# Six instead of eight batches of sums on VectorE in the first chunk of a field-interaction kernel

### What does this kernel compute?

```python
# B = 2048 samples, 40 fields, 64 elements, float32
e = jnp.stack([tbl_0[ids[:, 0]], ..., tbl_39[ids[:, 39]]], axis=1)
p = e[:, rowidx]                                 # 780 pairs (i < j)
q = e[:, colidx]
z = jnp.einsum('bie,fie,bif->bi', p, param, q)
h = jnp.concatenate([z, dense_ctx], axis=1)      # 796
h = jnp.maximum(h @ W_top1 + b_top1, 0.0)        # 512
h = jnp.maximum(h @ W_top2 + b_top2, 0.0)        # 256
y = h @ W_top3
```

### What was edited?

In the first chunk VectorE sums the samples batches 3, 7, 10, 13, 16 and 19 and ScalarE the other sixteen; in the other chunks the lists are as they were. The lists now hold pairs of chunk and batch, and what is derived from them (the order of the reductions, the numbers of the buffers, the counts that are waited for) follows.

```diff
-DVE_SUMS = [1, 4, 7, 9, 12, 15, 18, 20]
-ACT_SUMS = [i for i in range(NS) if i not in DVE_SUMS]
+DVE_SUMS = []
+ACT_SUMS = []
+for _c, _i in product(range(NCH), range(NS)):
+    _dve = [1, 4, 7, 9, 12, 15, 18, 20] if _c else [3, 7, 10, 13, 16, 19]
+    (DVE_SUMS if _i in _dve else ACT_SUMS).append((_c, _i))
...
-    if _kind == "samples" and _x in DVE_SUMS:
+    if _kind == "samples" and (_c, _x) in DVE_SUMS:
         _waiting.append((_c, _x, _u % BATCH))
...
-for _c in range(NCH):
-    for _i in ACT_SUMS:
-        for _t in range(BATCH):
-            _at = max(_at + 3, 4 * (NB * _c + AT["samples", _i] + 1) + 2 * _t + SLACK)
-            ACT_AT.setdefault(_at // 4, []).append((_c, _i, _t))
+for (_c, _i), _t in product(ACT_SUMS, range(BATCH)):
+    _at = max(_at + 3, 4 * (NB * _c + AT["samples", _i] + 1) + 2 * _t + SLACK)
+    ACT_AT.setdefault(_at // 4, []).append((_c, _i, _t))
...
         def sampled(c, i, t):
-            by = DVE_SUMS if i in DVE_SUMS else ACT_SUMS
-            return BT * (len(by) * c + by.index(i)) + t
+            by = DVE_SUMS if (c, i) in DVE_SUMS else ACT_SUMS
+            return BT * by.index((c, i)) + t
 
         def group_end(c, by, g):
-            return BT * (len(by) * c + sum(1 for i in by if i < PER_GROUP * (g + 1)))
+            return BT * sum(1 for x in by if x < (c, PER_GROUP * (g + 1)))
...
-                    if x in ACT_SUMS:
+                    if (c, x) in ACT_SUMS:
```

### What did one profiled run look like?

How to read it: one execution, slowest core, us unless ns; L and a number is a source line. 1 busy time by engine, 2 the same in 40 slices (tenths; PEclk the granted TensorE clock), 3 DMA queues, 4 the chain that set the end, 5 groups by cost and what they waited for, 6 DMA issues and landing times.

```text
span 1246.5 us, 21605 instructions
## 1 busy us (share of the span) xinstructions
PE 1174.0 (94%) x5664; PEld 420.1 (34%) x5664; DVE 1059.0 (85%) x932; ACT 936.4 (75%) x7305; POOL 604.6 (49%) x646
## 2 busy tenths in 40 slices
PE   1459999999999999999999999999999999999989
PEld 0123333333333333333333333333333333333323
DVE  0239999999998889898999889899999888899980
ACT  0027988899857976899759786989867887689871
POOL 6776676666664546766224446667406443000000
PEclk9879999999999999999999999999999999999999
DMA  4122323332232222232222222232213222111100
GB/s 140 42 42 67 77 75 74 74 75 73 71 76 59 64 60 64 67 77 67 61 61 60 60 60 65 66 79 74 68 44 75 58 60 56 43 51 44 52 9 1
DMA packets 50547, 77.66 MB, mean 62 GB/s; under 512 B 14004, under 2 KB 14260, under 8 KB 50296
## 3 DMA queue, kind: packets, MB, share of 16 engines
q1 hardware_dynamic: 29936, 55.26, 15.0%
q0 software_dynamic: 20480, 21.01, 9.4%
q10 hardware_dynamic: 8, 0.01, 0.0%
HBM read 76.22 MB, written 0.01 MB: 61 GB/s over the span
## 4 chain that ended last, share of the span: by engine, by line
PE 78%; DVE 10%; issue 6%; POOL 4%; DMA 2%; ACT 0%; DVEq 0%; POOLq 0%
PE ring L550 27%; PE ring L556 22%; PE z_ps L569 14%; PE aux L488 6%; DVE prod L478 4%; POOL kept L356 4%; PE aux L520 3%; DVE sums L448 2%; PE ring L488 2%; PE aux L495 2%; DVE dve_prod L478 2%; DMA kept<-tbl,idx 2%; DVE act_prod L478 2%; PE aux L502 1%; PE ring L495 1%
## 5 line engine op out<-in xcount | busy, mean ns | idle before, releaser
L403 ACT ACTIVATE act_prod<-act_prod 128x64 f32<-128x64 f32 x3584 | 856.7, 244 | 73.5 <-DVE act_prod L478 72.1
L403 ACT ACTIVATION_READ_ACCUMULATOR act_prod<-act_prod 128x1 f32 x3584 | 684.0, 191 | 0.0
L478 DVE TENSOR_TENSOR prod<-ring,emb 128x1024 f32<-128x1024 f32 x448 | 517.8, 1216 | 104.5 <-PE ring L551 103.8
L356 POOL DMA_INDIRECT stage<-tbl,idx x384 | 362.3, 943 | 326.3 <-PE aux L520 183.1
L550 PE MATMUL ring<-emb,raw 64*128 64x512 f32 x896 | 442.9, 618 | 14.5 <-issue 4.7
L551 PE MATMUL ring<-emb,raw 64*128 64x512 f32 x896 | 443.1, 618 | 0.0
L556 PE MATMUL ring<-raw,emb 64*128 64x512 f32 x704 | 362.9, 621 | 1.7
L557 PE MATMUL ring<-raw,emb 64*128 64x512 f32 x704 | 363.2, 622 | 0.0
L356 POOL DMA_INDIRECT kept<-tbl,idx x256 | 241.6, 944 | 117.3 <-issue 87.7
L478 DVE TENSOR_TENSOR act_prod<-ring,kept 128x1024 f32<-128x1024 f32 x224 | 263.1, 1217 | 37.0 <-PE ring L557 36.7
L550 PEld LDWEIGHTS ring<-emb,raw 64*128 64x128 f32 x896 | 156.3, 189 | 243.9 <-issue 139.6
(11 more groups left out here) (33 smaller groups left out, 202.4 us busy)
## 6 DMA issues: line engine op xcount, KB each, us to landing
raw<-param_b SPq DMA_DIRECT2D x200, 256.0 KB
stage<-tbl,idx POOLq DMA_INDIRECT x384
kept<-tbl,idx POOLq DMA_INDIRECT x256, 2.5
W<-W1g SPq DMA_DIRECT2D x1, 1792.0 KB, 8.4
W<-W2t SPq DMA_DIRECT2D x1, 512.0 KB, 9.6
idx<-ids_t SPq DMA_DIRECT2D x1, 240.0 KB, 4.3
z<-dense_t SPq DMA_DIRECT2D x4, 32.0 KB, 2.5
idx<-ids_t SPq DMA_DIRECT2D x1, 80.0 KB, 2.0
```

The costliest lines, as they stand in the source:

```text
L356: pool.indirect_dma_start(to[:, t, E * (f % 2) : E * (f % 2) + E], None, tables[f], bass.IndirectOffsetOnAxis(ap=idx[:, c, f, t : t + 1], ...
L403: op = act.activation(part, part, ACT.Copy, accum_out=sums[:, t, at : at + 1])
L478: dve.tensor_tensor(to, ring[:, n % RING, :, :], by, ALU.mult).then_inc(prod_done, 1)
```

### What were the times without the change?

| | |
|---|---|
| median of 3 runs | 1250.86 us (1250.23 to 1251.02) |
| the profiled execution | 1248.34 us |
| its span in the profile | 1246.5 us |
| TensorE busy | 1174.0 us (94%) |
| VectorE busy | 1059.0 us (85%) |
| ScalarE busy | 936.4 us (75%) |
| GpSimd busy | 604.6 us (49%) |
| mean granted TensorE clock | 0.99 |

### What was expected?

VectorE was taken to bound the first chunk from about 120 us; 5 us gained, less 1 to 2 us of waits and 0.7 us lost early, was said to leave 3 to 4 us: 1247.4 us, range 1243.5 to 1251.5.

### What happened to the run time?

The edit hardly moved the run time (+0.26%).

The changed kernel takes 1253.93 us (median of 14 runs, 1252.33 to 1255.61) against 1250.83 us for the kernel before (14 runs, 1248.34 to 1251.67): the ratio is 1.0026, 95% interval 1.0018 to 1.0034. It became slower by 3.1 us, where some 3.5 us less had been forecast.

What follows compares the result with a forecast made beforehand.

Steps and rivals of the forecast that it cites:

- The bound: First chunk from about 120 us on: VectorE bounds the kernel, busy 49.86 of 50 us between 200 and 250 us.
- The gain: First chunk: of eight reductions taken from VectorE, two give nothing, six about 0.85 us each, 5 us together.
- The 9.3 us that TensorE was said to need for eight units: First chunk: TensorE's own time for eight units, an estimate, so each counted reduction gives less than 1.13 us.
- The early loss: Early in the first chunk: 0.7 us lost where the save of a pair of fields queues behind a sum.
- The sum: The forecast's net gain in the first chunk: 3 to 4 us, while later chunks stay as they are.
- by my count it just keeps up: First chunk: ScalarE just manages eight more sums, 30.6 us; VectorE waits 1 to 2 us in all.
- The lag of 20 us: First chunk: ScalarE's six product buffers hide some 20 us of its lag.
- The strongest way to the other side: ScalarE falls behind in three-batch rows, VectorE waits for buffers, TensorE for late saves; kernel ends near 1254 us.
- The chance of 0.09: Whole kernel: the chance given to its becoming slower by over 0.2%, 0.09.

### Why was the prediction wrong?

**What decided it.** The changed kernel is 3.1 us slower because VectorE, which sets the pace of the first chunk, waits 6.82 us (3.09, 0.97, 1.30 and 1.46 us) for product buffers that ScalarE has not yet summed, and these waits outweigh the reductions saved. They come from two things together. With three batches in a row ScalarE has no time to spare, and its instruction order makes it stand idle for 6.60 us of that stretch, behind saves of results that TensorE has yet to make. With one sum scheduled two units after the last instead of three, and the same work on every engine, ScalarE is idle for 3.82 us, VectorE's waits for it are 3.94 us, and the kernel takes 1247.53 us, below the 1250.30 us of the kernel before on that chip. With batches 1, 4, 7, 10, 13, 16 and 19 on VectorE, seven instead of six, ScalarE has at most two in a row, there is no wait for it, and the kernel takes 1246.46 us.

**The bound was right.** The prediction held that VectorE bounds the first chunk from about 120 us on and that later chunks would not move. The profile lists no wait of VectorE between 118 and 345 us before, and the shift made in the first chunk, 2.76 us, is still 2.70 us at the last samples batch.

**The gain was near, and slightly underrated.** Two of the eight reductions were said to give nothing and six some 0.85 us each, 5 us together. In the traces the fourth samples batch (number 3) starts at 121.22 us before and 121.82 us after, so the first two gave nothing. From there 30 reductions became 24. The shift at the end of the chunk is 0.60 (early) + 6.82 (for ScalarE) + 1.29 (for TensorE, 1.07 and 0.22) less what was saved, and comes to 2.76 us: so 5.95 us were saved, 0.99 us each. This is the net of what the faster VectorE waited for TensorE at the end of the chunk, 1.41 us there against 0.28 us before. The 9.3 us that TensorE was said to need for eight units, from which the 0.85 us came, stood on no row, and no run measured it by itself. With only one batch less on VectorE than before and the early batches left there, four reductions less gave 3.77 us from that same batch on, 0.94 us each.

**The early loss was there, and overrated.** 0.7 us had been put down to a save of fields that queues behind a sum; that save came at 115.44 instead of 114.85 us, and batch 3 starts 0.60 us later. But 0.18 us of this stood already at the second samples batch (97.95 against 97.77 us), before the first sum that was moved, so 0.42 us are the queue's. All three traces with the new early order lose 0.42 or 0.43 us between these two batches, and the three with the old order nothing.

**The sum was a little off.** A gain of 5 us less 1 to 2 us of waits and 0.7 us is 2.3 to 3.3 us, not the "3 to 4 us" of the prediction. That moves nothing here.

**The step that failed: "by my count it just keeps up: the six product buffers hide some 20 us of lag, and VectorE waits 1 to 2 us in all".** The waits measured 6.82 us. For the amount of work the count was about right. The sum that frees unit 91's buffer ended at about 199.0 us; without the 6.60 us of idle time it would have ended near 192.4 us, and VectorE without its waits would have asked for it near 192.3 us (my estimate from these traces). But the count took ScalarE as a queue that works whenever a product is ready. It runs its program in order, and saves that TensorE must first make possible stand between the sums. At 123.66 us it had products waiting and stood still for 3.82 us for a duo (a pair of fields that TensorE transposes), then 1.41 us for z (a group of sums of the fields batches) before 145.36 us and 1.37 us for another duo before 178.84 us. The Trainium skill, "Trainium Architecture — The Big Picture", section "Inside one NeuronCore", says that each engine has an instruction stream of its own and that they synchronize only through semaphores; the trace agrees, with 3.82 us of idle time in front of one save, until TensorE released it, while products lay ready.

The lag of 20 us was not there to be had either. In a row of three batches the product of unit 55 needs the buffer of unit 45, and VectorE reaches the one 13.65 us after the other (133.13 to 146.78 us). The sum that frees it stands behind a save of z, which TensorE released only at about 145.3 us, so it could not begin before 145.86 us and took its 3.82 us from there, however early ScalarE had been otherwise. That the buffers are where the time goes was shown by a seventh: with seven for ScalarE and four for VectorE, the waits for ScalarE's buffers are 1.0 us, and against the kernel before with the same buffers the change moved the end of the first chunk by -2.77 us instead of +2.76 us.

**The strongest way to the other side was the one that came, with its reason half right.** It named three ScalarE batches in a row, and VectorE waiting for buffers, near 1254 us. But it let the whole chunk "take ScalarE's time". It did not: between 90 and 340 us ScalarE was busy for 239.19 us in the changed kernel and for 242.77 us with the one sum moved, more work done in the same window and an earlier end. The chance of 0.09 was too low, as the places of the sums in the program could have been compared with the units of the products and of the saves.

**What is not settled.** The two profiled executions differ by 4.3 us, of which 1.7 us lie behind the last samples batch, where the granted clock fell to 0.50 after and stayed at 1.00 before. That fall has a steady price: from the start of that batch to the end it takes 50.3 us in the three traces with it (the changed kernel, the same with seven buffers, and the fastest kernel, with the early batches given back) and 48.6 us in the three without. So it does not follow the kernel's speed, but why it comes in some executions no run tested, nor how often it comes in those that were not profiled. With the one sum moved the kernel stands 2.8 us below the kernel before and not 3.1 us above, 5.9 us in all; the first chunk's 3.76 us and 1.7 us for the clock in these two traces would make up 5.5 us of it, but how much of the second the medians hold is not known.

### What carries over to other kernels?

Before moving work to an engine that runs several kinds of work in program order, compare, for each buffer it frees, where the freeing instruction stands in its order with where the buffer is needed; an average of work and slack doesn't show this. If the freeing instruction stands behind the need, or behind a wait for something that is made just then, idle time is built in, and where the engine has no time to spare its consumer waits for all of it. Here moving one sum by one place took some 4 us from the first chunk, and 5.9 us between medians, more than the whole move of work had promised. And spread what is moved: seven batches spread over the chunk on VectorE gave a kernel 3.8 us faster than the one before, six with three of ScalarE's in a row at the start one that is 3.1 us slower.

Read a wait's releaser with care where an instruction waits for two things. With the one sum moved, the profile put VectorE's last wait for a buffer, 1.40 us at unit 91, down to TensorE, whose work for that unit lay two microseconds back; what ended just then was ScalarE's sum.

### What did the runs show of the hardware?

After TensorE stood idle for 2.69 us in the changed kernel, for VectorE's waits at units 90 and 91, its granted clock was 0.83 over the next ten microseconds and 0.50 for two of them, and matmuls that took 0.59 to 0.70 us took up to 1.22 us. TensorE's timeline, then the windows:

```profile
200.39 0.70 PE L551 MATMUL ring<-emb,raw 64*128 64x512 f32 x1 [2.69 <-DVE act_prod L479]
...
202.92 1.22 PE L551 MATMUL ring<-emb,raw 64*128 64x512 f32 x1
```

```profile
200.00:210.00 10.00, 9.61 (x44) 3.72 (x46) 8.93 (x9) 9.79 (x80) 6.88 (x8) 0.83 0.22 50
202.00:204.00 2.00, 2.00 (x8) 1.16 (x10) 1.73 (x2) 1.79 (x13) 1.49 (x2) 0.50 0.05 11
```

Part of this stretch was granted 1.2 GHz in place of 2.4 GHz, and VectorE, which TensorE hardly ever holds up there, waited 1.07 us for it. So in this trace the waits for buffers cost a little more than their length: 7.9 us for 6.82 us. It does not always come so: after the longer idle time of 3.08 us that ended at 151.15 us in the same trace the granted clock stayed at 1.00:

```profile
151.15 0.69 PE L551 MATMUL ring<-emb,raw 64*128 64x512 f32 x1 [3.08 <-DVE act_prod L479]
```

```profile
150.00:160.00 10.00, 8.85 (x48) 3.23 (x48) 10.00 (x9) 10.00 (x83) 6.56 (x8) 1.00 0.20 51
```

The other surprise was the price of the exchange of product buffers: with four for VectorE instead of five, and seven for ScalarE instead of six, the kernel before took 1257.99 instead of 1250.30 us, though the work is the same. Some 2.6 us of that arise in each of the second and third chunks; where in them was not looked into.
